# A perceiver kernel: pairs of value tiles in one PSUM bank in the first cross attention, its prologue reordered, and later factors in the second

## The diff under test

In L0 each natural group now covers two tiles (the last one a single tile) and fills a bank of 512 columns, and the groups stand at periods 0, 2, 4, ... only. Four tiles of the second half are projected ahead instead of three. In L1 the factors groups move from periods 3 and 11 to 4 and 12, and the addition to O from 6 and 14 to 5 and 13. The prologue of L0 turns the context while the small weights load, splits weights and biases before the queries are made, projects the first values before the queries are turned, and leaves three memsets to GpSimd.

```diff
-        self.ahead = 2 if kept else 3
-        self.added_at = 6 if kept else 5
-
-
-        self.before = self.context_groups() + [("natural", 0, t) for t in range(TILES)] \
-            + [("natural", 1, t) for t in range(self.ahead)] \
+        self.ahead = 2 if kept else 4
+        self.in_bank = 1 if kept else 2
+        self.tiles = range(0, TILES, self.in_bank)
+        self.begun = [t for t in self.tiles if t < self.ahead]
+        self.added_at = 5
+        self.factors_at = 4 if kept else 3
+
+
+        self.before = self.context_groups() + [("natural", 0, t) for t in self.tiles] \
+            + [("natural", 1, t) for t in self.begun] \
...
-        return (1 - start % 2, t, start > 0) if t < TILES else None
+        return (1 - start % 2, t, start > 0) if t in self.tiles else None
...
-        factors = [("factors", h // 8 - 1)] if h % 8 == 3 and not (kind == "first" and h == 3) else []
+        factors = [("factors", h // 8 - 1)] if h % 8 == self.factors_at and not (kind == "first" and h < 8) else []
...
+    def together_with(self, t):
+
+        return range(t, min(t + self.in_bank, TILES))
...
                 if kind != "final":
-                    if kind != "first":
+                    if kind == "first":
+                        sp.wait_ge(mask_ready, 1)
+                    else:
                         sp.wait_ge(L0.negmax, b * HEADS)
-                        sp.sem_inc(sp_asked, 1)
+                    sp.sem_inc(sp_asked, 1)
                     mask_load(b + 1, (m + 1) % 3)
...
+            pool.memset(bk16[:, :], 0.0)
+            pool.memset(qx[:, 0:2048], 0.0)
+            pool.memset(O[:, :], 0.0).then_inc(stage("x0.cleared"), 1)
             after(pool, "headmask")
             mask_convert(0, 0)
...
-                leading(L, place, natural_group(L, slot, t, 0), L.cols // 2, 1.0 / WSCALE)
+                leading(L, place, natural_group(L, slot, t, 0), len(L.together_with(t)) * L.cols // 2, 1.0 / WSCALE)
...
-                if h % 8 == 2 and not (kind == "first" and h == 2):
+                if h % 8 == L.factors_at - 1 and not (kind == "first" and h < 8):
...
             layernorm("x0", X[:, :], xn[:, :])
-            take("x0.xT", xT[:, :, :], ps_ring[:, 0:D].rearrange("p (c n) -> p c n", c=DC))
+            take("x0.xT", xT[:, :, :], ps_s[:, 1024:1024 + D].rearrange("p (c n) -> p c n", c=DC))
+            context(L0, [(g, L0.at_first(g), i + 1) for i, g in enumerate(L0.context_groups())])
             arrived(dve, "x0")
-            after(dve, "x0.q")
-            split_weights([(w[:, :, q * P:(q + 1) * P], q * D + v * P, P)
-                           for q in range(2) for v, w in enumerate((wk0, wv0))]).then_inc(stage("x0.w16"), 1)
-
-            after(dve, "ident")
-            link(dve.memset(bk16[:, :], 0.0))
+            after(dve, "x0.cleared")
...
+            split_weights([(w[:, :, q * P:(q + 1) * P], q * D + v * P, P)
+                           for q in range(2) for v, w in enumerate((wk0, wv0))]).then_inc(stage("x0.w16"), 1)
+            after(dve, "x0.q")
...
-            link(dve.memset(qx[:, 0:2048], 0.0))
...
-            link(ins)
-            dve.memset(O[:, :], 0.0).then_inc(stage("x0.qx"), 1)
+            ins.then_inc(stage("x0.qx"), 1)
+            first_values(L0, L0.tiles)
             after(dve, "x0.qxT")
...
-                dst = claim(L, at)[:, 0:w]
+                bank = claim(L, at)
                 bias = L is L0
                 passes = [(c, x, y) for c in range(DC) for x, y in ((0, 0), (0, 1), (1, 0))]
-                for i, (c, x, y) in enumerate(passes):
-                    ins = pe.matmul(dst, ctxT[:, x, c, t * P:(t + 1) * P], w16[:, c, y, half * w:(half + 1) * w],
-                                    start=i == 0, stop=i == len(passes) - 1 and not bias)
-                if bias:
-                    ins = pe.matmul(dst[:, 0:P], ones16[:, :], bk16[:, half * P:(half + 1) * P], start=False, stop=True)
+                for n, tile in enumerate(L.together_with(t)):
+                    dst = bank[:, n * w:(n + 1) * w]
+                    for i, (c, x, y) in enumerate(passes):
+                        ins = pe.matmul(dst, ctxT[:, x, c, tile * P:(tile + 1) * P], w16[:, c, y, half * w:(half + 1) * w],
+                                        start=i == 0, stop=i == len(passes) - 1 and not bias)
+                    if bias:
+                        ins = pe.matmul(dst[:, 0:P], ones16[:, :], bk16[:, half * P:(half + 1) * P], start=False, stop=True)
                 filled(L, at, ins)
...
             after(pe, "ident")
-            turn_norm("x0.xT", "x0.xn", xn)
+            after(pe, "x0.xn")
+            turn(xn, ps_s[:, 1024:1024 + D], DC).then_inc(stage("x0.xT"), 1)
+            pe.wait_ge(L0.ctx_in, 16)
+            for g in L0.context_groups():
+                context(L0, g, L0.at_first(g))
             arrived(pe, "x0")
             after(pe, "x0.xT.sb")
             project(ps_o[:, 0:D], lambda c: xT[:, c, :], lambda c: wq0[:, c, :]).then_inc(stage("x0.q"), 1)
+            out_of_ring(L0, [L0.at_first(c) for c in L0.last_in_banks(L0.context_groups())])
+            after(pe, "ones16")
+            after(pe, "x0.bk")
+            after(pe, "x0.w16")
+            first_values(L0, L0.tiles)
             after(pe, "x0.qx")
...
             after(pe, "x0.q16")
-            after(pe, "x0.w16")
-            after(pe, "x0.bk")
-            after(pe, "ones16")
             cross(L0)
```

More of the change, by code:

```diff
@@ L72, in __init__ @@
             self.banks_first.update({("natural", 0, t): bank for t, bank in enumerate((0, 1, 2, 0, 0, 1, 2))})
-            self.banks_first.update({("natural", 1, t): t for t in range(self.ahead)})
+            self.banks_first.update({("natural", 1, t): t for t in self.begun})
         self.ctx_in = None if kept else sem(name + "_ctx_in")
@@ L400, in natural_group @@
             swapped = L is L1 and t >= SPLIT
-            return half_of_keys(L, slot, (t,)).rearrange("p (h part d) -> p h part d", part=2,
+            return half_of_keys(L, slot, L.together_with(t)).rearrange("p (h part d) -> p h part d", part=2,
                                                          d=L.dv)[:, :, 1 - part if swapped else part, :]
@@ L864, in cross @@
                 if not L.crossbar:
-                    first_values(L, range(TILES))
-                for t in range(L.ahead):
+                    first_values(L, L.tiles)
+                for t in L.begun:
                     natural(L, L.slot(L.start, 1), 1, t, L.at_first(("natural", 1, t)))
@@ L1001, in natural @@
             def natural(L, slot, half, t, place, high):
-                trailing(L, place, high, natural_group(L, slot, t, 1), natural_group(L, slot, t, 0), L.cols // 2, 1.0 / WSCALE)
+                trailing(L, place, high, natural_group(L, slot, t, 1), natural_group(L, slot, t, 0),
+                         len(L.together_with(t)) * L.cols // 2, 1.0 / WSCALE)
             def keys(L, x, place):
@@ L1216, in _ @@
                                           op0=ALU.mult, op1=ALU.subtract))
+            after(dve, "ident")
             link(dve.tensor_scalar(bkf[:, 2 * D:3 * D], bk16[0:2, :], ident[0:2, 0:1], None, ALU.mult))
```

## The computation

```python
def _split_heads(x):
    B, S, _ = x.shape
    return x.reshape(B, S, NHEADS, D_K).transpose(0, 2, 1, 3)
q = _split_heads(query @ Wq + bq)
k = _split_heads(key @ Wk + bk)
v = _split_heads(value @ Wv + bv)
scores = jnp.einsum('bhqd,bhkd->bhqk', q, k) / np.sqrt(D_K).astype(np.float32)
scores = jnp.where(mask == 0, jnp.float32(-1000000000000.0), scores)
weights = jax.nn.softmax(scores, axis=-1)
out = jnp.einsum('bhqk,bhkd->bhqd', weights, v)
```

## The kernel as it stood

| what | number |
|---|---|
| time, median of 3 (range) | 1616.23 us (1612.14 to 1617.9) |
| profiled execution: its time, its span | 1618.04 us, 1616.2 us |
| 0 to 40 us: busy PE, DVE, ACT | 16.02, 16.55, 6.34 us |
| 100 to 300 us (L0): busy PE, DVE, ACT, POOL | 178.54, 182.68, 171.65, 166.63 us |
| 100 to 300 us: granted clock, DMA share | 1.00, 0.94 |
| 300 to 500 us (L0): busy PE, DVE, ACT, POOL | 178.96, 182.69, 171.33, 170.65 us |
| 100 to 500 us: DVE vals L993 waits for ACT vals L802 | 15.2 us in 31 waits |
| 100 to 500 us: DVE ctxT L993 waits for ACT ctxT L802 | 11.4 us in 20 waits |

### Its profile

One profiled execution on the slowest core, in us unless ns is written; L12 is line 12 of the kernel. 1 busy time (PEld: TensorE's weight loads), 2 busy tenths in 40 slices (PEclk: granted clock), 3 DMA queues, 4 the chain that ended last, 5 costly groups with the idle time before them and its releaser, 6 DMA issues.

```text
span 1616.2 us, 43393 instructions
## 1 busy us (share of the span) xinstructions
PE 1427.8 (88%) x17233; PEld 955.3 (59%) x17233; DVE 1173.2 (73%) x2624; ACT 1053.6 (65%) x2152; POOL 790.1 (49%) x749
## 2 busy tenths in 40 slices
PE   4888888888888866989999999999999999975899
PEld 2666666666666545864555555555555555554788
DVE  4798999989999856447777777777777777764443
ACT  1788888888888733546666666666666666651465
POOL 2688888888888830004444444444444444440000
PEclk9999999999999967999999999999999999996899
DMA  7599999999989873928888989899988989872596
GB/s 212 112 193 182 181 178 180 187 182 183 182 180 177 149 199 117 310 38 172 161 156 151 173 155 167 156 154 168 167 159 148 174 156 166 147 137 74 181 338 214
DMA packets 736508, 275.35 MB, mean 170 GB/s; under 512 B 667994, under 2 KB 725812, under 8 KB 736052
## 3 DMA queue, kind: packets, MB, share of 16 engines
q1 hardware_dynamic: 736308, 272.59, 81.9%
HBM read 92.57 MB, written 12.98 MB: 65 GB/s over the span
## 4 chain that ended last, share of the span: by engine, by line
PE 55%; DVE 16%; ACT 12%; issue 12%; DMA 2%; POOL 1%; SPq 1%; DVEq 0%; ACTq 0%; POOLq 0%
PE ps_ring L1490 13%; PE ps_o L1567 11%; PE ps_s L1530 5%; PE ps_o L1701 5%; DVE probsT L993 5%; PE ps_s L1538 3%; PE ps_s L1673 3%; DVE vals L993 3%; ACT vals L802 2%; PE ps_ring L1441 2%; PE ps_o L1441 2%; ACT kT L829 2%; DVE kT L1007 2%; DVE O L1061 2%; ACT probs L829 2%
## 5 line engine op out<-in xcount | busy, mean ns | idle before, releaser
L1490 PE MATMUL ps_ring<-w,ctxT 128*128 128x512 f16 (+1 forms) x1842 | 361.3, 333 | 18.9 <-DVE kT L1007 15.1
L1020 DVE CUSTOM_DVE_ANT_0 masked_s<-ps_s,pad,neg 128x896 f32<-128x896 f32 x224 | 256.8, 1147 | 78.7 <-issue 57.0
L1490 PEld LDWEIGHTS ps_ring<-w,ctxT 128*128 128x128 f16 x1842 | 160.6, 98 | 171.1 <-DVE kT L1007 26.4
L829 ACT ACTIVATE probs<-masked_s,neg 128x896 f32<-128x896 f32 x224 | 234.1, 1045 | 3.1 <-DVE neg L1020 2.7
L737 POOL CAST expert_w<-probs 128x896 f16<-128x896 f32 x112 | 104.2, 930 | 249.3 <-ACT probs L829 249.0
L802 ACT ACTIVATE vals<-ps_ring 128x256 f16<-128x256 f32 (+1 forms) x248 | 117.5, 474 | 164.7 <-PE ps_ring L1490 138.0
L739 POOL TENSOR_TENSOR expert_w<-probs,expert_w 128x896 f16<-128x896 f32 x112 | 212.1, 1894 | 9.0
L993 DVE SCALAR_TENSOR_TENSOR vals<-ps_ring,vals 128x256 f16<-128x256 f32 (+1 forms) x248 | 133.4, 538 | 69.9 <-ACT vals L802 69.0
L1567 PEld LDWEIGHTS ps_o<-probsT,vals 128*32 128x32 f16 (+1 forms) x6160 | 133.3, 104 | 55.3 <-issue 45.9
L1567 PE MATMUL ps_o<-probsT,vals 128*32 128x128 f16 (+1 forms) x6160 | 154.3, 222 | 13.0 <-DVE O L1061 6.2
L993 DVE SCALAR_TENSOR_TENSOR probsT<-ps_ring,probsT 128x384 f16<-128x384 f32 (+1 forms) x224 | 135.8, 616 | 7.8 <-ACT probsT L802 6.9
(11 more groups left out here) (359 smaller groups left out, 2834.2 us busy)
## 6 DMA issues: line engine op xcount, KB each, us to landing
expert_w<-in_L_ffn_W_dram SPq DMA_DIRECT2D x32, 1024.0 KB, 6.1
third<-in_ctx_dram SPq DMA_DIRECT2D x14, 896.0 KB, 6.2
kept_ctxT<-ctxT SPq DMA_DIRECT2D x14, 896.0 KB, 4.9
expert_w<-in_L_ffn_W_in_dram SPq DMA_DIRECT2D x8, 1024.0 KB, 6.6
expert_w<-in_L_ffn_W_out_dram SPq DMA_DIRECT2D x8, 1024.0 KB, 7.2
ctxT<-kept_ctxT SPq DMA_DIRECT2D x14, 512.0 KB, 5.3
ctxT<-kept_ctxT SPq DMA_DIRECT2D x14, 384.0 KB, 4.2
probsT<-expert_w SPq DMA_TRANSPOSE x168, 4.5
```

The source lines that it names most:

```text
L829: act.activation(whole(L, k), masked_s[:, k % 2, :], ACT.Exp, bias=neg[:, m if h >= 0 else (m + 2) % 3, k:k + 1], scale=-1.0, accum_out=ro ...
L1020: dve.tensor_tensor_reduce(masked_s[:, n, :], ps_s[:, 1024 * n:1024 * n + BLK], added, 1.0 if L.masked else -1.0, neg[:, (m + 2) % 3, h:h ...
L1490: ins = pe.matmul(dst, ctxT[:, x, c, t * P:(t + 1) * P], w16[:, c, y, half * w:(half + 1) * w], start=i == 0, stop=i == len(passes) - 1 an ...
```

## Forecast, written ahead of the run

VectorE was taken to bound L0's body, TensorE close behind, and TensorE to bound L1. Gains of 8 (prologue), 5 (L0 body) and 4 (L1) sum to 17: 1616 - 17 = 1599, about 1600 us; range 1582 to 1619, 8 chances in 10.

## Measured

Faster: a run takes 1.3% less time than it did.

The changed kernel takes 1593.85 us (median of 4, 1592.85 to 1598.2) against 1616.64 us for the kernel before, measured beside it. The ratio is 0.9869, with a 95% interval of 0.9843 to 0.9896: 1.3% faster. The time lies in the range forecast. Two of the gains, the prologue's and that of the second cross attention (L1), came out larger than the sum had them, and the term for the body of the first (L0) had the wrong sign.

A forecast was written before the change was run, and what follows sets the result against it.

The forecast's parts named there:

- L1, counted as 4 us: In L1, factors groups one period later find one other group ahead instead of three, shortening TensorE's bank waits; 4 us gained.
- its own upper bound: In L1, TensorE's wait of 7.4 us in 400 for the factors' bank, over some 680 us: up to 12 us.
- The body of L0, counted as 5 us gained: In L0's blocks, a pair's copy saves VectorE 0.06 us; six fewer copies in each of 14 blocks give 5 us.
- as nothing: In L0's body, half the 15 us waits vanish in some periods, others grow in 0, 6, 8, 14; counted as zero.
- The prediction's way to a slower kernel: In L0, pairs come 0.5 us late in six of sixteen periods, 42 us in all, ending near 1636 us; slower: chance 0.13.
- the pair late: In L0, TensorE takes two times 1.05 us after the turned probabilities free the pair's bank; only then can ScalarE start.
- The prologue, counted as 8 us: In L0's prologue, context transposes run during weight loading; second half's values start near 30 us, not 40.22; 8 us gained.
- the fourth tile ahead: In L0's prologue, one more tile projected ahead, allowed for in the 8 us gain counted there.

## Review

### Why the prediction was right in its time and wrong in two of its terms

The main cause of the gain is the place of two steps in the second cross attention. With the factors moved from periods 3 and 11 to 4 and 12 and the addition to O from 6 and 14 to 5 and 13, and nothing else changed, the kernel took 1584.33 us, 0.981 of the kernel before (0.9787 to 0.9833), and a block of L1 49.38 us instead of 51.93. In the changed kernel, putting the factors back cost 1.87 us a block, putting the addition back 0.70 us. TensorE was the limit there, and its 24.4 us of idle time in twelve blocks were these two waits: 17.8 us for the factors' bank, which the value group of the same period still held, and 6.6 us for the addition. Without them it was busy for 592.60 of 592.60 us. The whole change gained less, 22.8 us: its pairs of tiles cost the body of the first cross attention (L0) 18.2 us, more than the 11.7 us that the new prologue gave.

- *L1, counted as 4 us: the mechanism was right, the size was not; it was 34.9.* The prediction read 7.4 us in 400 from two rows of the list of waits. The same wait also stood in two rows under the name of another buffer of the values (2.2 and 1.5 us more), and read by the whole group it was 17.8 us in twelve blocks. It left the addition out, though its row (4.4 us in 400) stood in the same list. And it took a third of its own upper bound without a reason. TensorE had no other idle time there, so the waits were won in full, and more: 2.55 us a block, against 24.4 / 12 = 2.03 us of waits. The rest, 0.52 us, is overlap of neighbouring multiplications that the waits had prevented.
- *The body of L0, counted as 5 us gained: wrong in sign, 18.2 us lost.* The saving of VectorE's work was there, 0.69 us a block where 6 x 0.06 = 0.36 was counted. The step that failed is that the waits, some shorter and some longer, were counted "as nothing": VectorE's idle time went from 3.30 to 5.59 us a block. The prediction's way to a slower kernel named this loss, as 0.5 us in six periods, 3 us a block and 42 us in all. The six periods with a pair did lose, 5.5 us a block, but the eight odd ones, with no value group left in them, gave 3.9 back. (Its end is also summed wrongly: 1616 - 17 + 42 is 1641 us and not 1636.) With single tiles in their old pattern, all else as changed, a block took 38.16 us again and the kernel 1571.84 us.
- *Why the pairs cost that.* The prediction had the pair late because two tiles are projected before a copy can begin, behind a bank held by turned probabilities, in periods 0, 6, 8 and 14. The first half shows in the timelines, the second does not. VectorE stands for the pair's copy in periods 0, 4, 8 and 12, 5.2 us a block against 1.5 before, and in none of these does TensorE wait for the pair's own bank. The periods grew where TensorE has more tiles to do: by 1.03 and 2.02 us in 4 and 12, which had none, by 0.26 to 1.14 in 0, 6, 8 and 14, which had one, and not at all in 2 and 10, which keep a single tile. Two runs say that neither the shared bank nor the place behind the keys is the whole. With a bank for each tile, in the same even periods, a block still took 39.63 us in the mean (39.34 at least); with the pair ahead of the keys 39.64 (39.44 at least). So 1.2 to 1.5 of the 1.6 us stay in both, which put all value groups in the even periods, beside keys and context. That this crowding is the cause is argued from these runs and the lengths of the periods, and not shown by a run of its own. The kernel that would show it is near: a tile's period follows from the number of tiles ahead, so that pairs with three ahead instead of four would stand in the odd periods. It was not run.
- *The prologue, counted as 8 us: the mechanism was right, the size too small; it was 11.7.* The second half's values started at 28.9 us, about as forecast (30), but by luck in the parts. The weights were split by 19.2 us and not by 15.5, because VectorE came to them behind the context's copies, and the new order of groups put the two groups of each column half of the context in one bank (two waits of 1.41 us; with single tiles the first values start 2.3 us earlier). Seven tiles took 7.3 us and not 10, and turning and copying the queries 2.3 and not 3.5. The term that was off in the end is the fourth tile ahead, for which about 2 us of the 10 were taken off again: from that start to the first maximum it took 5.2 us, against 5.6 us before with three tiles.
- *Between the attentions, not in the sum: 4.0 us lost.* The operations are the same there. The granted clock over that stretch was 0.86 in the kernel before and 0.84 in the changed one. With the addition put back late in L1, which comes after this stretch, the clock was 0.86 and the stretch took 156.3 us, not 160.0; so this is not of the change.

The sum 8 + 5 + 4 = 17 was near the measured 23 by luck: an L1 term 31 us too small met an L0 term 23 us too good. Only the cut by stages shows that.

### What to carry to other kernels

Cut a changed kernel's span at an instruction that occurs once per step, and judge each part of the change in its own stretch: here one part gave 35 us and hid another that cost 18, and without the latter the kernel takes 1571.84 us. Where engines pass results through a small ring in a fixed order, look for the group that claims a bank filled in its own period; moving that one a period later added no work here and gave 1.87 us of a block. Be slow to put two groups' work into one period: here the six periods with a pair grew by 5.5 us a block, more than the emptied ones gave back. And look at the banks again wherever the order of groups has changed, in the prologue too. On an engine with no other idle time, count such a wait in full. On one that waits for others anyhow, fewer instructions need not give anything: VectorE had 0.69 us less to do in a block of L0, and the block became 1.6 us longer.

### What the runs showed of the hardware

GpSimd's clearing of memory held up VectorE. The normalisation of x, a tensor_scalar over 128x256 numbers, took 0.41 us in the kernel before and 2.43 us in the changed one, where GpSimd cleared two tiles from 3.90 to 6.59 us; it ended at 6.74. In all six kernels with these memsets in that place it took 2.35 to 2.52 us, and in the run without them (the kernel before with only the steps of L1 moved) 0.41 us. The Trainium skill, "SBUF — State Buffer", section "Who interferes with whom", says that a VectorE copy, cast or tensor_scalar in a two-port mode and a GpSimd instruction take a shared pair of ports in turn, and that the second one blocks. The trace agrees in that VectorE is blocked, for 2.0 us; in which mode its instruction ran, it does not show. VectorE came during the first memset and was held until the second had ended as well. Little of this is time of the prologue: what TensorE does next is to turn the context, whose load landed only at 6.8 us, and it began at 7.34. No run kept the new prologue and placed the memsets elsewhere.

The granted clock of TensorE was 1.00 (its 2.4 GHz level) from 100 to 500 us in L0 and in the steady blocks of L1, and 0.83 to 0.86, a mean of times at 2.4 and at 1.2 GHz, over the stretch between the attentions. The same instructions took 156.0 to 156.7 us there at 0.86, 157.0 and 157.4 us at 0.85, and 158.2 to 160.0 us at 0.84 or 0.83, in the eight profiles. So a difference of up to 4 us in this stretch says nothing of a change.
